# Eight-column attention heads in row halves of TensorE, with another order of the products

**Trace summary.** The page is one execution under the profiler, slowest core; times in us unless marked ns, Lnnn a source line. Parts: engine busy times, 40 slices in busy tenths (PEclk is TensorE's granted clock), DMA queues, the critical chain, the costliest instruction groups (busy, mean ns, idle before and its releaser), DMA issues. The chain is left out here.

```text
span 2419.5 us, 31456 instructions
## 1 busy us (share of the span) xinstructions
PE 1896.1 (78%) x8382; PEld 934.8 (39%) x8458; DVE 1774.8 (73%) x3305; ACT 1016.7 (42%) x1969; POOL 883.1 (36%) x835
## 2 busy tenths in 40 slices
PE   4989988989383798569996983898755888839997
PEld 2433333433162343422223441444621233337775
DVE  4788888787646775368883485874367999879998
ACT  1334333334232466025774101565145666525553
POOL 3567666666302133120001013232102666634443
PEclk8899999999686899679998897999685988859998
DMA  2000000000002652153430005541002000020000
GB/s 86 3 5 5 3 5 5 3 5 3 27 1 83 124 86 45 55 147 58 71 57 2 0 1 158 90 82 34 4 16 53 0 0 0 0 88 1 0 0 18
DMA packets 104886, 86.17 MB, mean 36 GB/s; under 512 B 20978, under 2 KB 99316, under 8 KB 104148
## 3 DMA queue, kind: packets, MB, share of 16 engines
q1 hardware_dynamic: 104788, 85.02, 15.8%
HBM read 46.71 MB, written 19.92 MB: 28 GB/s over the span
## 5 line engine op out<-in xcount | busy, mean ns | idle before, releaser
L503 PE MATMUL bank<-stg_kM_st,stg_q_st 128*128 128x512 bf16 (+3 forms) x726 | 240.1, 340 | 67.6 <-PEq L265 53.0
L2168 ACT ACTIVATE l0a_core_probs<-bank 128x512 f32<-128x512 f32 x256 | 152.1, 598 | 326.4 <-PE bank L2081 320.6
L521 PE MATMUL bank<-stg_q_st,stg_kE_st 128*128 128x512 bf16 (+3 forms) x748 | 236.6, 332 | 20.3 <-ACT l1f_core_probs L584 6.1
L1483 POOL TENSOR_TENSOR l3scan_hc<-l3scan_state,l3scan_c_sb 128x512 f32<-128x512 f32 x128 | 162.2, 1270 | 81.9 <-DVE l3scan_state L1465 74.2
L555 DVE TENSOR_REDUCE l1f_core_rowmax<-bank 128x1 f32<-128x512 f32 x256 | 158.8, 679 | 36.6 <-PE bank L503 27.5
L2008 DVE TENSOR_REDUCE l0a_core_rowmax<-bank 128x1 f32<-128x512 f32 x256 | 168.8, 664 | 18.9 <-PE bank L1988 17.2
L1423 PE MATMUL bank<-l3scan_hc,ident 128*128 128x512 f32 x256 | 152.9, 688 | 30.2 <-DVE l3m_zs L1475 21.0
L584 ACT ACTIVATE l1f_core_probs<-bank 128x512 f32<-128x512 f32 x256 | 139.3, 598 | 80.9 <-PE bank L521 77.1
L2198 POOL TENSOR_TENSOR l0a_core_total<-l0a_core_total,l0a_core_probs 128x1024 f32<-128x1024 f32 x64 | 155.0, 2422 | 8.6 <-ACT l0a_core_probs L2168 1.6
L1988 PE MATMUL bank<-l0a_core_k_hi,l0a_core_q_split 128*128 128x512 f32 x256 | 150.4, 595 | 9.2 <-DVE l0a_core_rowmax L2008 5.4
L1465 DVE TENSOR_TENSOR_SCAN l3scan_state<-l3scan_decay,bank 128x512 f32<-128x512 f32 x128 | 153.9, 1208 | 1.5 <-ACT l3scan_decay L1445 1.5
(11 more groups left out here) (503 smaller groups left out, 4354.1 us busy)
## 6 DMA issues: line engine op xcount, KB each, us to landing
l3g_w<-in_l3f_w SPq DMA_DIRECT2D x18, 256.0 KB, 5.9
stg_v_st<-l1a_v_v_pad SPq DMA_DIRECT2D x16, 256.0 KB, 5.1
stg_v_st<-l1f_v_v_pad SPq DMA_DIRECT2D x16, 256.0 KB, 5.1
stg_v_st<-l2a_v_v_pad SPq DMA_DIRECT2D x16, 256.0 KB, 4.9
stg_q_st<-l1a_q_scr SPq DMA_DIRECT2D x16, 192.0 KB, 3.4
stg_kM_st<-l1a_k_scr SPq DMA_DIRECT2D x16, 192.0 KB, 4.3
stg_kE_st<-l1a_k_scr SPq DMA_DIRECT2D x16, 192.0 KB, 4.9
stg_q_st<-l1f_q_scr SPq DMA_DIRECT2D x16, 192.0 KB, 3.4
```

The lines of the kernel that those rows point to most:

```text
L503: mm = nc.tensor.matmul(out[:, 0:keys_to(qt)], q_st[g][:, h, qt * P:(qt + 1) * P], kM_st[g][:, h, 0:keys_to(qt)], start=True, stop=not causal)
L521: nc.tensor.matmul(e_bank[s % E_BANKS][:, q_from(kt):SEQ], kE_st[g][:, h, kt * P:(kt + 1) * P], q_st[g][:, h, q_from(kt):SEQ], start=True, ...
L1483: nc.gpsimd.tensor_tensor(hc[n % HC_RING][:, :], state[n % RING][:, :], c_sb[n % RING][:, :], ALU.mult).then_inc(hc_done, 1)
L2168: nc.scalar.activation(probs[p % 2][:, kt, h, :], e_bank[(p + s + (s >= SUM_AT)) % 2][:, :], ACT.Exp, scale=scale).then_inc(exp_done, 1)
```

**Old kernel.**

| what | value |
|---|---|
| median of three runs | 2419.74 us (2414.19 to 2432.5) |
| the profiled execution's own time | 2421.45 us |
| its span | 2419.5 us |
| mean granted TensorE clock | 0.874 |
| PE busy | 1896.1 us (78%) |
| VectorE busy | 1774.8 us (73%) |
| ScalarE busy | 1016.7 us (42%) |
| GpSimd busy | 883.1 us (36%) |

**Computes.**

```python
def _L1_attn_ref(x, w_qkv, w_out, b_out):
    ...
    logits = jnp.einsum('bhqd,bhkd->bhqk', q, k) * scale
    ...
    logits = logits + (1.0 - mask)[None, None, :, :] * big_neg
    attn = jax.nn.softmax(logits, axis=-1)
    out = jnp.einsum('bhqk,bhkd->bhqd', attn, v)
    ...
def _L1_ffn_ref(...):
    ...
    attn = jnp.einsum('bhqd,bhkd->bhqk', q, k) / np.sqrt(DH).astype(np.float32)
    attn = jax.nn.softmax(attn, axis=-1)
    sa = jnp.einsum('bhqk,bhkd->bhqd', attn, v)
    ...
def _L2_attn_ref(...):
    ...
    scores = jnp.einsum('bhtd,bsd->bhts', q, k) / jnp.sqrt(jnp.float32(D))
    scores = jnp.where(mask[None, None], scores, -jnp.inf)
    probs = jax.nn.softmax(scores, axis=-1)
    attn = jnp.einsum('bhts,bsd->bhtd', probs, v)
```

**Modification.** Each half of the 128 partitions now holds two heads of a unit: the 48 term rows at 0 and at 64, with the maxima rows behind them, in one query and one key tile (the key tile served twice before). Steps go in pairs, one product of each half. Values are read from their own tile and no longer staged. The score products have three banks, the maxima products and the transposed maxima four, and the lead of the maxima products is 24 steps instead of 32. The probability product runs in two column parts between the pairs. In the causal cores VectorE adds the mask in the same instruction that takes the maximum, and an additional fp32 product stands ahead of each transpose. Four additional products run once ahead of the first scores. All loops are written out. In the diff, of the inner functions of the core the new text alone is shown.

```diff
-def load_group(eng, b, g, qk_scr, v_pad, staging, staged):
-
-    q_st, kM_st, kE_st, v_st = staging
-    tokens, heads = bass.ts(b, SEQ), slice(GROUP * g, GROUP * (g + 1))
-    q_rows, k_rows = (scr.rearrange("j (d h) t -> (j d) h t", h=HEADS)[:, heads, tokens] for scr in qk_scr)
-    eng.dma_start(q_st[g][0:TERM_ROWS, :, :], q_rows).then_inc(staged[g], 16)
-    eng.dma_start(kM_st[g][0:TERM_ROWS, :, :], k_rows).then_inc(staged[g], 16)
-    eng.dma_start(kE_st[g][0:TERM_ROWS, :, :], k_rows).then_inc(staged[g], 16)
-    eng.dma_start(v_st[g][:, :, :, :], v_pad[:, bass.ts(b, TPS), heads, :]).then_inc(staged[g], 16)
-
-
...
-            if consts:
-                mask, identb = consts
-                nc.vector.tensor_copy(mask[:, :], w["mask"][:, :])
-                nc.vector.tensor_copy(identb[:, :], env.ident[:, :])
+            if mask is not None:
+                nc.vector.memset(mask[:, 0:SEQ - P], 0.0)
+                nc.vector.tensor_copy(mask[:, SEQ - P:SEQ], w["mask"][:, :])
...
-    q_st = [st.sb(f"q_st{s}", [P, GROUP, SEQ], BF16) for s in range(SLOTS)]
-    kM_st = [st.sb(f"kM_st{s}", [P, GROUP, SEQ], BF16) for s in range(SLOTS)]
-    kE_st = [st.sb(f"kE_st{s}", [P, GROUP, SEQ], BF16) for s in range(SLOTS)]
-    v_st = [st.sb(f"v_st{s}", [P, TPS, GROUP, 32]) for s in range(SLOTS)]
-    zeroed = st.sem("zeroed")
+    q_st, k_st = ([st.sb(f"{n}{s}", [P, 2, SEQ], BF16) for s in range(SLOTS)] for n in ("q_st", "k_st"))
     with nc.Block() as block:
         @block.vector
         def _(dve):
-            for tile in (*kE_st, *kM_st[:2]):
-                last = nc.vector.memset(tile[:, :, :].rearrange("p h t -> p (h t)").bitcast(F32), 0.0)
-            last.then_inc(zeroed, 1)
-            dve.wait_ge(zeroed, 1)
-            for tile in kE_st:
-                nc.vector.memset(tile[MAX_ROW:MAX_ROW + M_PARTS, :, :], -1.0)
+            for tile in k_st:
+                for r in range(2):
+                    nc.vector.memset(tile[HALF_ROWS * r + 32:HALF_ROWS * (r + 1), :, :], -1.0)
 
         @block.gpsimd
         def _(pool):
-            for tile in (*q_st, *kM_st[2:]):
-                nc.gpsimd.memset(tile[:, :, :].rearrange("p h t -> p (h t)").bitcast(F32), 0.0)
-    return q_st, kM_st, kE_st, v_st
-
-
...
 
     nc, causal = env.nc, cfg["causal"]
     scale = 1.0 / math.sqrt(DH)
-    q_st, kM_st, kE_st, v_st = staging
+    q_st, k_st = staging
     STEPS = GROUP * TPS
-    E_BANKS, M_BANKS = (4, 2) if causal else (2, 4)
-    FIRST_BANKS = 4
-    T_STEP = 3
-    e_bank, m_bank, o_bank, t_bank = env.bank[0:E_BANKS], env.bank[E_BANKS:E_BANKS + M_BANKS], env.bank[6], env.bank[7]
+    UNITS = BATCH * GROUPS
+    AHEAD = STEPS + STEPS // 2
+    o_bank = env.bank[7]
     probs = st.sb("probs", [P, TPS, GROUP, SEQ])
     rowmax = [st.sb(f"rowmax{i}", [P, STEPS]) for i in range(2)]
     m_part = [st.sb(f"m_part{i}", [STEPS, M_PARTS, P], BF16) for i in range(2)]
@@ -468,13 +460,6 @@
     turned, m_split, split_step = (st.sem(n) for n in ("turned", "m_split", "split_step"))
     pv_done, o_kept, masked = (st.sem(n) for n in ("pv_done", "o_kept", "masked"))
     m_rows = [st.sem(f"m_rows{s}") for s in range(SLOTS)]
-    if causal:
-        mask, identb = consts
-        tick = st.sb("tick", [P, 1])
-        tock = st.sb("tock", [P, TPS])
-        ticked = st.sem("ticked")
-
-    EXP0, MAX0, PV0, KEPT0 = E_BANKS, M_BANKS, TPS, 1
 
...
+    def half(r):
+        return slice(HALF_ROWS * r, HALF_ROWS * r + TERM_ROWS)
+    def with_max(r):
+        return slice(HALF_ROWS * r, HALF_ROWS * (r + 1))
+    def m_step(n):
+        i, s = divmod(n, STEPS)
+        qt, j, r = TPS - 1 - s // GROUP, s % GROUP // 2, s % 2
+        return i, s, qt, j, r, 2 * TPS * r + TPS * j + qt
+    def e_step(n):
+        i, s = divmod(n, STEPS)
+        kt, j, r = s // GROUP, s % GROUP // 2, s % 2
+        return i, s, kt, j, r, 2 * r + j
+    M_LAST = STEPS * UNITS
+    bank_of, before = {}, {}
+    def give_banks():
+        held = {}
+        def give(key, banks, n):
+            bank = banks[n % len(banks)]
+            bank_of[key], before[key] = env.bank[bank], held.get(bank)
+            held[bank] = key
+        every, maxima, scores = (0, 1, 2, 3, 4, 5, 6), (0, 1, 2, 3), (4, 5, 6)
+        for n in range(STEPS):
+            give(("m", n), every, n)
+        give(("t", 0), every, STEPS)
+        for n in range(STEPS, AHEAD):
+            give(("m", n), every, n + 1)
+        used = 0
+        for n in range(0, M_LAST, 2):
+            for k in range(2):
+                give(("e", n + k), scores, n + k)
+            if turns_at(n):
+                give(("t", turns_at(n)), maxima, used)
+                used += 1
+            for k in range(2):
+                if n + k + AHEAD < M_LAST:
+                    give(("m", n + k + AHEAD), maxima, used)
+                    used += 1
+    def turns_at(n):
+        i, s = divmod(n + AHEAD - 2, STEPS)
+        return i - 1 if s == 0 and i <= UNITS else 0
+    def wait_bank(pe, key):
+        if before[key] is None:
+            return
+        kind, n = before[key]
+        if kind == "m":
+            pe.wait_ge(max_done, n + 1)
+        elif kind == "t":
+            pe.wait_ge(m_split, n + 1)
+        else:
+            pe.wait_ge(exp_done, n + 1)
+    def pe_m(pe, n):
+        i, s, qt, j, r, _ = m_step(n)
+        g = i % GROUPS
         if s == 0:
+            pe.wait_ge(staged[g], 64 * (i // GROUPS + 1))
+        wait_bank(pe, ("m", n))
+        nc.tensor.matmul(bank_of["m", n][:, 0:keys_to(qt)], q_st[g][half(r), j, qt * P:(qt + 1) * P], k_st[g][half(r), j, 0:keys_to(qt)],
+                         start=True, stop=True).then_inc(m_ready, 1)
+    def pe_t(pe, i):
+        pe.wait_ge(max_done, STEPS * (i + 1))
+        wait_bank(pe, ("t", i))
         if causal:
+            nc.tensor.matmul(bank_of["t", i][:, P:SEQ], env.ident[:, :], env.xT[:, P:SEQ], start=True, stop=True)
+        nc.tensor.transpose(bank_of["t", i][0:STEPS, 0:P], rowmax[i % 2][:, :], env.ident[:, :]).then_inc(turned, 1)
+    def pe_e(pe, n):
+        i, s, kt, j, r, _ = e_step(n)
+        g = i % GROUPS
         if s == 0:
+            pe.wait_ge(m_rows[g], 32 * M_PARTS * (i // GROUPS + 1))
+        wait_bank(pe, ("e", n))
+        nc.tensor.matmul(bank_of["e", n][:, q_from(kt):SEQ], k_st[g][with_max(r), j, kt * P:(kt + 1) * P],
+                         q_st[g][with_max(r), j, q_from(kt):SEQ], start=True, stop=True).then_inc(e_ready, 1)
+    def pe_v(pe, i, kt, part):
+        b, g = divmod(i, GROUPS)
+        whole = causal and kt >= 2
+        if whole and part:
+            return
+        if part == 0:
+            if causal:
+                pe.wait_ge(masked, TPS * i + kt + 1)
+            else:
+                pe.wait_ge(exp_done, STEPS * i + GROUP * (kt + 1))
+            if kt == 0 and i:
+                pe.wait_ge(o_kept, i)
+        middle = (q_from(kt) + SEQ) // 2
+        cols = slice(q_from(kt), SEQ) if whole else (slice(q_from(kt), middle), slice(middle, SEQ))[part]
+        for h in range(GROUP):
+            mm = nc.tensor.matmul(o_bank[32 * h:32 * (h + 1), cols], v_pad[:, TPS * b + kt, GROUP * g + h, :],
+                                  probs[:, kt, h, cols], start=kt == 0 and part == 0, stop=kt == TPS - 1 and (whole or part == 1))
+        if whole or part:
+            mm.then_inc(pv_done, 1)
+    def pe_keep_busy(pe):
+        for _ in range(4):
+            nc.tensor.matmul(o_bank[:, :], env.ident[:, :], env.xT[:, 0:SEQ], start=True, stop=True)
+    def dve_max(dve, n):
+        i, s, qt, j, r, col = m_step(n)
+        dve.wait_ge(m_ready, n + 1)
+        src, out = bank_of["m", n][:, 0:keys_to(qt)], rowmax[i % 2][:, col:col + 1]
         if causal:
+            nc.vector.tensor_tensor_reduce(out=src, in0=src, in1=mask[:, SEQ - keys_to(qt):SEQ], scale=1.0,
+                                           scalar=-3.0e38, op0=ALU.add, op1=ALU.max, accum_out=out).then_inc(max_done, 1)
         else:
+            nc.vector.tensor_reduce(out, src, AX.X, ALU.max).then_inc(max_done, 1)
+    def dve_split(dve, i):
         dve.wait_ge(turned, i + 1)
+        rows = bank_of["t", i][0:STEPS, 0:P]
+        nc.vector.tensor_copy(m_part[i % 2][:, 0, :], rows).then_inc(split_step, 1)
         dve.wait_ge(split_step, i + 1)
+        nc.vector.tensor_tensor(m_part[i % 2][:, 1, :], rows, m_part[i % 2][:, 0, :], ALU.subtract).then_inc(m_split, 1)
+    def act_keep(act, i):
+        b, g = divmod(i, GROUPS)
+        act.wait_ge(pv_done, TPS * (i + 1))
+        nc.scalar.copy(o_raw[:, g, b * SEQ:(b + 1) * SEQ], o_bank[:, :]).then_inc(o_kept, 1)
+    def act_exp(act, n):
+        i, s, kt, _, _, h = e_step(n)
+        if s % GROUP == 0 and i:
+            act.wait_ge(pv_done, TPS * (i - 1) + kt + 1)
+        act.wait_ge(e_ready, n + 1)
+        nc.scalar.activation(probs[:, kt, h, q_from(kt):SEQ], bank_of["e", n][:, q_from(kt):SEQ], ACT.Exp,
+                             scale=scale).then_inc(exp_done, 1)
```

(187 more changed lines are left out.)

28 lines of the change are left out of this document (7 added, 21 removed).

**Outcome.** The edit cost 2.7% of the run time.

The changed kernel takes 2487.98 us (median of four runs, 2482.32 to 2489.05) against 2421.68 us before; the ratio is 1.0266, with a 95% interval of 1.0223 to 1.0309. It is slower by 66 us. The profiled execution has a span of 2480.5 us against 2419.5, so 61 us more.

A forecast was written before the change was run, and what follows sets the result against it. The prediction took PE to bound l1f, the limit then moving to VectorE. Gains of 27 us (l1f and first scores), 24 (causal cores) and 10 (loads, zeroing) sum to 61 us: 2360 us, between 2325 and 2402.

The forecast's parts named there:

- the price of the late maxima: Causal cores: 4 us taken off each core's 16 us gain, leaving 12 each, 24 together.
- a margin of 0.4 us a unit: Core l1f: 11 us a unit allowed where VectorE's limit was put at about 10.6.
- four transfers of 0.58 us and the landing against six steps: Maxima's shorter lead: four row transfers at some 0.58 us of issue each, and the landing, must fit into six steps.
- The rival that came true: Unit starts: scores wait about 2.5 us for maxima rows, clock falls; some 2445 us; slower by over 1%: 0.06.
- VectorE's mask pass: Causal cores: two-operand maximum over 512 columns takes 0.69 us, plain reduction 0.62; 256 mask products of 0.23 us go away.
- The row halves: Core l1f: two heads' products run side by side, so a step pair needs some 0.44 us of PE instead of 0.88.
- the 11 allowed: Core l1f: 11 us a unit instead of 12.4, over 16 units a gain of 22 us.
- the 9 assumed: Causal cores: 9 us a unit against some 10, 16 us per core before the deduction for late maxima.
- The smaller terms: Outside the units: smaller loads and less zeroing about 10 us; eight products fewer ahead of the first scores 5 us.

**Why the prediction was wrong.**

**The forecast of faster failed on one term: the price of the late maxima.** The prediction took 4 us off each causal core for them, and in l1f (the core without a causal mask) only left a margin of 0.4 us a unit. With the lead put back to 32 steps and everything else of the change kept, the kernel took 2352.37 us instead of 2487.98: the short lead cost 136 us, about 60 in each causal core (198.1 to 137.6 us from first to last exponential in l1a) and 23 in l1f (181.3 to 158.4). Most of that is the time at which the maxima rows arrive: with the lead still short but the rows sent by two transfers instead of four, the kernel took 2378.18 us, 110 less. The late rows are the main cause of the slowdown; the short lead turns a gain of 69 us into a loss of 66.

**Why the rows are late.** The shorter lead moves transpose, split and row transfers from near a unit's start to step 10 of 16, and the change makes the way longer at the same time: four transfers, issued one after another over 2.65 us, where the kernel before issued two over some 1.2, and in the causal cores an fp32 product ahead of the transpose. From that product to the first score that needs the rows 5.8 us pass in l1a; in l1f, which has no such product, 4.7 us pass from the transpose on. The prediction set four transfers of 0.58 us and the landing against six steps, but added up neither side. By its own 0.62 us a step the six steps of l1f are 3.7 us, less than the 4.7; and in a causal core the last steps of a unit exponentiate only 128 or 256 columns and are shorter still. So TensorE idles 1.3 us at each of 15 unit starts in l1f and 1.5 in l1a, and ScalarE 2.7 in l1a. With two transfers no product of l1a waits for the rows, and l1f takes 158.6 us, as with the long lead.

Of this last step of the chain, the time from a transfer's start to use, the Trainium skill says in "DMA: Bandwidth & Descriptors", section "Anatomy of one DMA — SWDGE (gpsimd) path", that a transfer has a fixed cost of about 2 us besides what depends on its size (stated there for the path through GpSimd, while these transfers are issued by SyncE). The trace shows a similar size: the issue of the last of four transfers begins at 874.00 (871.98 + 2.65, less the 0.63 that one issue takes), and the first product follows at 875.73, 1.73 us later.

**The clock is the second part.** The granted clock in l1a fell from 1.00 to 0.76, so part of the products ran at 1.2 GHz. When six products without use were put where TensorE idled, the clock rose to 0.92 to 0.96 and the kernel took 2442.4 us, 45.6 less; each causal core shortened by 20 to 22 us. So of the 60 us that a causal core loses some 20 come with the clock. TensorE's products waited 23.4 us for the rows in all of l1a, its weight loads 30.5; the remaining 10 to 17 us were not taken apart. They are not wait for the rows alone: with two transfers that wait was gone, and l1a still took 22.7 us more than with the long lead, at a clock of 0.87. Where the transpose and its fp32 product stand in a unit may matter there; no run shows it.

**The rival that came true was named, and mispriced.** The prediction said that units might start with scores waiting about 2.5 us for the rows while the clock falls, and gave some 2445 us for it, with a chance of 0.06 for any slowdown of over 1%. The mechanism is the one that the runs show, though in l1f the clock stayed at 1.00. But its own figures do not give 2445: 48 units at 2.5 us are 120 us, which on top of the 2360 forecast makes 2480, close to the 2488 measured. The size of the danger and its chance were both put too low.

**VectorE's mask pass did no harm.** The prediction priced the pass at 0.69 us against 0.62 for a plain one and still expected a gain. Replaced by a plain maximum, it left both causal stretches as they were (198.1 and 198.7 us in l1a). VectorE is busy 26 of 40 us there and waits for TensorE.

**The row halves work as forecast.** Two 512-column products of 64 or 48 rows, one in each half, finish within 0.41 us, and pairs start 0.23 us apart where single products started 0.22 apart. The Trainium skill, "TensorEngine Tiling (Array Packing)", section "Key Properties", states that tiles operate independently and that different ones can load weights and multiply in parallel; with 0.23 us a pair and 0.22 a single one, the trace agrees. With the rows in time TensorE is no longer what l1f waits for: VectorE is busy 39.86 of 40 us, a unit takes 9.9 us (158.4 / 16) against the 11 allowed, so l1f gains 41 us and not 22. A causal unit takes 8.6 us (137.6 / 16) against the 9 assumed; it took 9.5 before (152.7 / 16) and not the 10 that the prediction set against it. So a causal core gains 15 us, near the 16 that were counted ahead of the deduction for late maxima, from two readings that were both too high.

**The smaller terms came out by luck.** For smaller loads and less zeroing the prediction had 10 us, for eight maxima products fewer ahead of the first scores 5. In the changed kernel everything outside the three stretches is 13.8 us shorter, close to the sum of 15. But with the lead of 32 steps, where loads and zeroing are as small, it is 5 us longer than before and 18.8 longer than in the changed kernel. So the 10 us for loads and zeroing do not show, and what was gained there came with the shorter lead; eight products at 0.62 us in three cores make some 15 of it, an estimate. Why the long lead ends 5 us above the kernel before was not taken apart. Its 69 us are all won inside the cores.

**Late rows need not cost this much.** In the kernel before, the transpose and transfers were moved to step 11 of a unit: 2438.69 us, 18 us more, with the clock at 1.00 and l1f unchanged. TensorE's products waited 8.8 us for the rows in l1a there, and the core lost 9.4. In the changed kernel the steps are faster, the way is longer, and TensorE has less to do. Of these only the way was tested: two transfers fewer gave back 110 us, and the fp32 product left out ahead of each transpose gave 38 (2449.71 us). The two are not to be added, as both shorten the same chain; the shares of the faster steps and of the lower load were not separated.

**What to carry to other kernels.**

When a change makes the steps shorter, every chain that has to fit into a number of steps gets less room: count it again in microseconds, from the first instruction that starts it to the one that waits, against the shortest steps of the loop and not the mean. Serial issues of small transfers belong in that count; joining four into two was worth 110 us here, where units waited for them. And try products that are to hold the clock in the gap first, not ahead of the work that ends it: six in the gap gained 46 us, one ahead of each transpose lost 38. Both belong to a kernel whose rows are late; the better remedy was to start the chain earlier, at 2352.37 us.

**What the runs showed of the hardware.**

- TensorE's busy time did not tell its clock: in 40 us it was busy 34.9 us in l1f at a clock of 1.00, 33.6 in l1a at 0.76, and 35.6 in l1a without the fp32 product at 0.62. The busy time is itself stretched where the clock is low: a part of the fp32 product takes 819 ns in the mean in the changed kernel and 562 with the long lead. So these figures do not say what the clock goes by.
- A row maximum with a mask added in the same pass is two instructions on VectorE, the pass (711 ns for 512 columns) and an accumulator read (138 ns). The read overlaps the next pass: two 512-column passes started 0.60 us apart (at 871.88 and 872.48), where plain reductions started 0.62 apart. So the second operand added nothing to the spacing.
- One transfer can write a row into each of two partition halves: two of them were issued over 1.04 us, 0.52 each, where four single-row transfers took 2.65, 0.66 each.
